# A graph network kernel: who makes the pick matrices, in what order the start runs, and narrower last matmuls

**Profiler page.** The page is one execution under the profiler, slowest core; times in us unless marked ns, Lnnn a source line. Parts: engine busy times, 40 slices in busy tenths (PEclk is TensorE's granted clock), DMA queues, the critical chain, the costliest instruction groups (busy, mean ns, idle before and its releaser), DMA issues. The chain is left out here.

```text
span 2323.9 us, 30180 instructions
## 1 busy us (share of the span) xinstructions
PE 1826.9 (79%) x9970; PEld 1385.6 (60%) x9970; DVE 1367.8 (59%) x2502; ACT 580.7 (25%) x1196; POOL 1302.5 (56%) x1300
## 2 busy tenths in 40 slices
PE   3329465499789998899977778878999898898894
PEld 3218354388789997888865545435765346564363
DVE  7992010012744555533355367999378996579995
ACT  0100000000354453455544423222311002211015
POOL 2777777777776777777100135672545723456631
PEclk8759687799899999999988889999999999999997
DMA  8774213134355553555531356896567853667722
GB/s 339 304 281 148 85 57 114 49 122 142 103 159 145 146 147 98 138 146 141 149 115 32 115 207 251 286 326 231 180 213 248 274 199 103 203 224 264 267 63 71
DMA packets 173342, 400.01 MB, mean 172 GB/s; under 512 B 46165, under 2 KB 80006, under 8 KB 169750
## 3 DMA queue, kind: packets, MB, share of 16 engines
q1 hardware_dynamic: 124358, 333.20, 42.9%
q0 software_dynamic: 48848, 65.06, 9.9%
HBM read 268.92 MB, written 129.21 MB: 171 GB/s over the span
## 5 line engine op out<-in xcount | busy, mean ns | idle before, releaser
L1889 PE MATMUL bank<-o_ring,h_parts 126*128 126x392 bf16 x3600 | 653.8, 333 | 87.0 <-DVE XA L1265 53.0
L742 POOL DMA_INDIRECT rings<-pool_in,list_src x408 | 405.9, 995 | 423.3 <-DVE rings L1277 208.1
L1889 PEld LDWEIGHTS bank<-o_ring,h_parts 126*128 126x128 bf16 x3600 | 339.4, 98 | 378.5 <-DVE XA L1265 125.2
L716 POOL DMA_INDIRECT places_and_list<-il_val,il_idx x392 | 429.2, 1095 | 135.8 <-issue 133.0
L1265 DVE TENSOR_TENSOR XA<-bank,XA 128x784 f32<-128x784 f32 x456 | 435.5, 966 | 64.2 <-PE bank L1889 63.8
L657 POOL DMA_INDIRECT adjacency<-total,place_i x392 | 377.4, 963 | 131.8 <-issue 117.6
L1042 DVE TENSOR_TENSOR lo_ring<-a_ring,hi_ring 128x640 fp32r<-128x640 f32 x250 | 204.3, 826 | 265.7 <-ACT x_hi_ring L1468 261.0
L1749 PE MATMUL bank<-hi_ring,x_hi_ring 128*128 128x320 f32 x1000 | 234.2, 316 | 26.8 <-DVE lo_ring L1042 18.2
L1462 ACT ACTIVATE hi_ring<-a_ring 128x640 fp32r<-128x640 f32 x250 | 184.3, 737 | 228.9 <-DMA a_ring<-adjacency 199.7
L1751 PE MATMUL bank<-lo_ring,x_hi_ring 128*128 128x320 f32 x1000 | 231.7, 313 | 0.0
L1753 PE MATMUL bank<-hi_ring,x_lo 128*128 128x320 f32 x1000 | 231.2, 313 | 0.0
(11 more groups left out here) (273 smaller groups left out, 1910.8 us busy)
## 6 DMA issues: line engine op xcount, KB each, us to landing
a_ring<-adjacency SPq DMA_DIRECT2D x315, 320.0 KB
running_max<-rings SPq DMA_DIRECT2D x102, 512.0 KB, 3.8
adjacency<-AT SPq DMA_DIRECT2D x25, 1600.0 KB, 5.5
o_ring<-picks SPq DMA_DIRECT2D x50, 784.0 KB, 6.3
o_ring<-places SPq DMA_DIRECT2D x25, 784.0 KB, 7.6
picks<-o_ring SPq DMA_DIRECT2D x25, 784.0 KB, 6.0
a_ring_b<-adjacency SPq DMA_DIRECT2D x60, 320.0 KB, 4.9
h_rows<-pool_in SPq DMA_DIRECT2D x75, 125.0 KB
```

Source lines behind the costliest of these rows:

```text
L716: pool.indirect_dma_start(out=IL, out_offset=bass.IndirectOffsetOnAxis(ap=il_idx[:, t:t + 1], axis=0), in_=il_val[:, t:t + 1], in_offset=N ...
L742: pool.indirect_dma_start(out=g_ring[:, u, :], out_offset=None, in_=H[l], in_offset=bass.IndirectOffsetOnAxis(ap=list_src[:, t:t + 1], axis=0)
L1889: last = pe.matmul(out[o], h_parts[0:ROWS, m % H_SLOTS, part, f * P:(f + 1) * P], o_ring[0:ROWS, m % O_SLOTS, cols[o]], start=part == 0 an ...
```

**Starting point.**

| | before |
| --- | --- |
| median of 3 runs | 2328.08 us |
| the profiled execution's own time | 2325.77 us |
| span of its trace | 2323.9 us |
| TensorE matmul (PE) busy | 1826.9 us, 79% |
| VectorE (DVE) busy | 1367.8 us, 59% |
| GpSimd (POOL) busy | 1302.5 us, 56% |
| ScalarE (ACT) busy | 580.7 us, 25% |
| scatter of the edges, L657, POOL | 392 instructions, 377.4 us busy, 963 ns each |
| picks' matmuls, L1889, PE | 3600, 653.8 us busy |
| high and low parts' matmuls, L1749, L1751, L1753, PE | 1000 each, 234.2, 231.7, 231.2 us busy |
| chunks' maximum, L1265, DVE | 456, 435.5 us busy, 966 ns each |
| the picks' comparison, L1285, DVE (3136 elements, bf16) | 25, median 967 ns |
| the picks' shift, L1577, ACT (3136 elements, bf16) | 25, median 2892 ns |

**Reference program.**

```python
# N = 3125 nodes, E = 50000 edges sorted by dst, D = 256, all float32
edge_index = jnp.stack([src, dst])
# layer 0: x @ W0, then segment_sum over src of w * support[dst], + bias
x = _layernorm(x + _L0_gnn_ref(x, edge_index, edge_weight, ...))
# layer 1: relu(concat[x, A x] @ W + b);  layer 2: (1 + eps) x + A x, two dense + batch norm + relu
x = _layernorm(x + _L1_gnn_ref(x, src, dst, edge_weight, ...))
x = _layernorm(x + _L2_gnn_ref(x, src, dst, edge_weight, ...))
# layer 3: three times a max over the neighbours
def _pool_max(h, edge_src, edge_dst):
    pooled = jax.ops.segment_max(h[edge_src], edge_dst, num_segments=N)
    cnt = jax.ops.segment_sum(jnp.ones((edge_dst.shape[0],), h.dtype), edge_dst, num_segments=N)
    return jnp.where((cnt > 0)[:, None], pooled, jnp.zeros((), h.dtype))
h1 = relu(x @ Wp1.T + bp1); p1 = _pool_max(h1); x = relu(concat[x, p1] @ Wm1.T + bm1)
p2 = _pool_max(x); y2 = relu(concat[x, p2] @ Wm2.T + bm2); x = _layernorm(y2 + x)
p3 = _pool_max(x); y3 = relu(concat[x, p3] @ Wm3.T + bm3); x = _layernorm(y3 + x)
x = _layernorm(x + that)
```

**Patch.** ScalarE makes the picks of the third pool and all later ones alone, in two passes: the distance to the own number (Abs), then 1 minus that, cut off at 0 (Relu). The unit matrix in bfloat16 for the count is made on VectorE from a running count, one row of which a small transfer turns into a column. SyncE writes 2 zero tiles instead of 5 ahead of the input, the list's fills come right after the input, and the scatter's usual branch stands first. `GROUPS0` has 8 groups whose last two have one tile each. In layers 1 and 2 the second half of the last column group is 248 columns wide in the matmuls instead of 320.

```diff
...
 NG = NT // GT
 GC = GT * P
 PIECE = GC // 2
+LAST_PIECE = -(-(N - (NG - 1) * GC - PIECE) // 8) * 8
 SLOTS0 = 2 * GT
 BLOCKS, CB = 28, 14
...
 BACK = FAR - 1
 PADS_PER_NODE = 3
-GROUPS0 = [range(0, 5), range(5, 10), range(10, 15), range(15, 20), range(20, 23), range(23, NT)]
+GROUPS0 = [range(0, 5), range(5, 10), range(10, 14), range(14, 18), range(18, 21), range(21, 23), range(23, 24), range(24, NT)]
 AROUND = BACK + CB + BACK
 QUARTERS = 4
...
 H_SLOTS = 4
 R_SLOTS = 4
+
+BY_SCALAR = 2
 HUGE = float(2 ** 120)
 LAYERS3 = 3
...
             eng.sem_inc(tick[name], 1)
         EARLY, LATE = range(2), range(2, GT)
-        AHEAD = GT
+
+        AHEAD = 2
         N_WEIGHT_LOADS = len(weights) - 1 + len(rows) + len(cols)
         Z = {"L1": 0, "prep": 1}
...
             sp.dma_start(dstH[:, :], halo(dst_flat, BACK + CH + FAR)).then_inc(halo_in, 16)
             sp.dma_start(srcH[:, :], halo(src_flat, BACK + CH)).then_inc(halo_in, 16)
+
+            sp.wait_ge(counted, 1)
+            sp.dma_start(own_no[:, :], count[0:1, :], allow_slow_non_contiguous=True
+                         ).then_inc(own_no_in, 16)
             sp.dma_start(dst_b[:, :, :], dst_blocks.rearrange("p (b e) -> p b e", b=BLOCKS)).then_inc(edges_in, 16)
             sp.dma_start(src_b[:, :, :], src_blocks.rearrange("p (b e) -> p b e", b=BLOCKS)).then_inc(edges_in, 16)
             sp.dma_start(w_b[:, :, :], w_blocks.rearrange("p (b e) -> p b e", b=BLOCKS)).then_inc(edges_in, 16)
-            sp.dma_start(eps1[:, :], eps.rearrange("(a b) -> a b", a=1).to_broadcast([P, 1])).then_inc(eps_in, 16)
+            sp.dma_start(eps1[:, :], eps.rearrange("(a b) -> a b", a=1).to_broadcast([P, 1])).then_inc(edges_in, 16)
             sp.wait_ge(zeros_ready, 1)
             sp.dma_start(A_rows[NP:NP + 1, :].rearrange("o (p c) -> (o p) c", p=P), AT[:, 0, 0:NT]).then_inc(a_zeroed[0], 16)
...
                 if t == AHEAD:
                     full = N // P
-                    sp.wait_ge(x_zero, 1)
+                    sp.wait_ge(fills_ready, 1)
                     sp.dma_start(XA[:, 0:full, :], x[0:full * P, :].rearrange("(t p) d -> p t d", p=P)).then_inc(x_in, 16)
                     sp.dma_start(XA[0:N - full * P, full, :], x[full * P:N, :]).then_inc(x_in, 16)
                     sp.dma_start(W0s[:, :, :], weights[0][1]).then_inc(w0_in, 16)
-                    for c in range(AHEAD // GT):
-                        sp.wait_ge(a_zeroed[c], 16 * (GT + (c == 0)))
+                    sp.wait_ge(fills_ready, 2)
+                    sp.dma_start(IL[0:CELLS, :].rearrange("(p c) o -> p (c o)", p=P), empty[:, :]).then_inc(il_zeroed, 16)
+                    sp.dma_start(IL[LIST0:LIST0 + CAP, :].rearrange("(p c) o -> p (c o)", p=P), pad_keys[:, :]).then_inc(il_zeroed, 16)
+                    for g, cell in enumerate((CELLS, LIST0 + CAP)):
+                        sp.dma_start(IL[cell:cell + 1, :], guards[0:1, g:g + 1]).then_inc(il_zeroed, 16)
+                    sp.wait_ge(a_zeroed[0], 16 * (AHEAD + 1))
                     sp.sem_inc(tiles_zero, AHEAD)
                 if t > AHEAD:
-                    sp.wait_ge(a_zeroed[(t - 1) // GT], 16 * ((t - 1) % GT + 1))
+                    sp.wait_ge(a_zeroed[(t - 1) // GT], 16 * ((t - 1) % GT + 1 + (t <= GT)))
                     sp.sem_inc(tiles_zero, 1)
                 sp.dma_start(A_rows[t * P:(t + 1) * P, :], AT[:, 0, :]).then_inc(a_zeroed[t // GT], 16)
-            sp.wait_ge(fills_ready, 1)
-            sp.dma_start(IL[0:CELLS, :].rearrange("(p c) o -> p (c o)", p=P), empty[:, :]).then_inc(il_zeroed, 16)
-            sp.dma_start(IL[LIST0:LIST0 + CAP, :].rearrange("(p c) o -> p (c o)", p=P), pad_keys[:, :]).then_inc(il_zeroed, 16)
-            for g, cell in enumerate((CELLS, LIST0 + CAP)):
-                sp.dma_start(IL[cell:cell + 1, :], guards[0:1, g:g + 1]).then_inc(il_zeroed, 16)
             for l in range(LAYERS3):
                 fill = AT[:, 0, 0:D].rearrange("p (h n) -> p h n", h=FH) if l < 2 else RT[:, :, 0:P]
                 sp.dma_start(S[l][NONE_ROW:NONE_ROW + P, :].rearrange("p (h n) -> p h n", h=FH), fill).then_inc(zero_row_in, 16)
...
                 pool.wait_ge(scattered[b % S_TURNS], 16 * CB * (b // S_TURNS + 1))
                 pool.sem_inc(blocks_done, 1)
-            with pool.If(serial):
-                scatter_serially()
-                pool.sem_inc(blocks_done, BLOCKS)
-                take_list()
-                for l in range(LAYERS3):
-                    gather_list(l)
-                    pool_serially(l)
-            with pool.Else():
+            with pool.If(fast):
                 for b in range(BLOCKS):
                     zeroed(b)
                     for t in range(b * CB, (b + 1) * CB):
...
                 for l in range(LAYERS3):
                     gather_list(l)
                     list_ends(l)
+            with pool.Else():
+                scatter_serially()
+                pool.sem_inc(blocks_done, BLOCKS)
+                take_list()
+                for l in range(LAYERS3):
+                    gather_list(l)
+                    pool_serially(l)
         @block.vector
         def _(v):
...
+            v.wait_ge(pool_const, 1)
+            v.tensor_tensor_scan(count[:, :], ones[:, :], ones[:, :], 0.0, ALU.mult, ALU.add).then_inc(counted, 1)
             v.wait_ge(halo_in, 32)
             link(v.tensor_scalar(pool_lo[:, :], srcH[:, :], float(BY_TILE), None, ALU.mult))
             v.tensor_scalar(pool_hi[:, :], pool_lo[:, :], TILE_SHIFT + 1, None, ALU.logical_shift_right)
...
                                         op0=ALU.add, op1=ALU.max))
             link(v.scalar_tensor_tensor(out=pool_key[:, :], in0=dstH[:, 0:BACK + CH], scalar=float(NPOOL), in1=pool_of[:, :],
                                         op0=ALU.mult, op1=ALU.add))
+            v.wait_ge(counted, 1)
+            v.wait_ge(own_no_in, 16)
+            v.tensor_scalar(ident_b[:, :], count[:, :], own_no[:, 0:1], None, ALU.is_equal).then_inc(ident_ready, 1)
             piece = CH // QUARTERS
             for q in range(QUARTERS):
                 own = pool_key[:, BACK + q * piece:BACK + (q + 1) * piece]
...
             v.wait_ge(reach_ready, 1)
             link(v.tensor_scalar(reach[0:1, 0:BLOCKS], reach_all[0:1, 0:BLOCKS], 1.0, 1.0, ALU.mult, ALU.add))
             v.tensor_copy(reach_i[:, 0:BLOCKS], reach[0:1, 0:BLOCKS])
-            v.tensor_copy(reach_i[:, BLOCKS:BLOCKS + 1], reach_all[0:1, BLOCKS:BLOCKS + 1]).then_inc(flag_ready, 1)
+            v.tensor_scalar(reach_i[:, BLOCKS:BLOCKS + 1], reach_all[0:1, BLOCKS:BLOCKS + 1], -1.0, 1.0, ALU.mult, ALU.add).then_inc(flag_ready, 1)
             for g, ks in enumerate(GROUPS0):
                 last = v.tensor_scalar(need[:, g, :], reach_all[0:1, BLOCKS + 1:], -float(ks[-1]), None, ALU.is_ge)
...
                 return X.rearrange("p (h n) -> p h n", h=FH)
             def pick(s):
+
+                if POOL_OF[s] >= BY_SCALAR:
+                    return
                 v.wait_ge(picks_moved, s + 1)
                 v.tensor_scalar(o_ring[:, s % O_SLOTS, :], o_ring[:, s % O_SLOTS, :], 0.0, None, ALU.is_equal).then_inc(picks_built, 1)
...
                 last.then_inc(r_ready, 1)
-            act.wait_ge(pool_const, 2)
-            act.activation(ident_b[:, :], ident[:, :], ACT.Copy).then_inc(ident_ready, 1)
             act.wait_ge(quarter_summed, QUARTERS)
             for t in range(NT):
                 if 4 * D * (t + 1) > 2 * BACK * (CH // 2):
...
                     slot = n % O_SLOTS
                     own = neg_other if s != POOLS[POOL_OF[s]][0] else neg_own
                     act.wait_ge(picks_in[slot], 16 * (n // O_SLOTS + 1))
-                    act.activation(o_ring[:, slot, :], o_ring[:, slot, :], ACT.Identity, bias=own[:, 0:1]).then_inc(picks_moved, 1)
+                    if POOL_OF[s] < BY_SCALAR:
+                        act.activation(o_ring[:, slot, :], o_ring[:, slot, :], ACT.Identity, bias=own[:, 0:1]).then_inc(picks_moved, 1)
+                    else:
+
+                        act.activation(o_ring[:, slot, :], o_ring[:, slot, :], ACT.Abs, bias=own[:, 0:1]).then_inc(picks_moved, 1)
+                        act.wait_ge(picks_moved, s + 1)
+                        act.activation(o_ring[:, slot, :], o_ring[:, slot, :], ACT.Relu, scale=-1.0, bias=ones[:, 0:1]).then_inc(picks_built, 1)
                 act.wait_ge(rows_in[n % R_SLOTS], rows_of(n))
                 if n >= H_SLOTS:
                     act.wait_ge(chunk_ready, used_by(n - H_SLOTS))
...
                     for j in range(GT):
                         pe.wait_ge(split_ready, m * GT + j + 1)
                         first, final = k == 0 and j == 0, k == NG - 1 and j == GT - 1
-                        a_hi = [hi_ring[:, j, o * PIECE:(o + 1) * PIECE] for o in range(2)]
-                        a_lo = [lo_ring[:, j, o * PIECE:(o + 1) * PIECE] for o in range(2)]
+
```

(22 more changed lines are left out.)

**Effect.** Faster: a run takes 0.61% less time than it did.

The changed kernel takes 2314.38 us (median of 10 runs, 2305.79 to 2320.08) against 2328.78 us for the kernel before (10 runs, 2322.1 to 2333.47): a ratio of 0.9939, 95% interval 0.9925 to 0.9952. That is 14.4 us less by the medians. The profiled execution took 2316.54 us, with a span of 2314.8 us.

The account below looks back on a forecast made before the run. Four stages each had their own limit: GpSimd's start, VectorE's normalization, TensorE in the aggregations, and busy VectorE or the pick chain in the pools. -10 - 3 - 8 - 10 + 17 = -14 us, from 2328 to 2314 us, range 2302 to 2326.

Parts of the forecast that it names:

- The start: Before GpSimd's first scatter, released by VectorE's ranking: third quarter some 8 us earlier, perhaps 2 us more; -10 us, carried to the end.
- a danger to its gain: First scatter held by GpSimd's own code loading or branch, not the ranking; part of the 2338 us case, slower 0.04.
- The groups at the scatter's end: At the scatter's end TensorE's one-tile last group begins about 3 us earlier, then VectorE's normalization sets the pace: -3 us.
- The 248-column matmuls: Layers 1 and 2 aggregations, TensorE always busy: 150 matmuls each, 30 ns less each; up to -9 us, counted -8 us.
- The single-tile pools: First pooling layer, VectorE busy 19.32 of 20 us: 14 picks of 0.97 us go, but DMA is at 0.94; -10 us.
- The two-tile pools: Paired pools wait for new picks: chain about 4.6 us longer for pools 2, 3, 4 and 2.4 us for 5; +17 us.

Follow-up runs that it names:

- the new start alone: Kernel before plus unit matrix from VectorE, 2 zero tiles ahead, fills after the input, usual branch first; old groups, widths and picks: 2315.56 us, ratio 0.9947.
- the unit matrix alone: Kernel before with only the unit matrix made on VectorE and two semaphores joined to others to make room: 2326.57 us against 2329.81 us, ratio 0.9982.
- the eight profiles: One profile each of the kernel before (2328.78 us), the changed kernel (2314.38 us) and the six experiment kernels.

**Why the prediction was right.**

The forecast was 2314 us (2302 to 2326), the measured time 2314.38 us. The main cause of the 14.4 us is the earlier start of GpSimd's scatter, 50.66 to 38.56 us, on an engine that then works without a break to 533.6 us and on whose last block everything after it waits. With the new start alone the kernel took 2315.56 us against 2327.47 us for the kernel before on the same chip (ratio 0.9947); with everything but the new start it took 2327.49 us against 2329.81 us (ratio 0.9981). All the rest together thus gave 2 to 4 us, its gains and its cost nearly cancelling.

- The start was put at -10 us, 8 of them by the unit matrix on VectorE and 2 by fewer zero tiles and the branch. It gave -12.1 us, and the split was off: the first block's places, which VectorE ranks, came 6.8 us earlier, and the gap between them and the scatter shrank by 5.3 us. That the ranking alone released the first scatter was read wrongly: the row named it, though the places had been ready 5.6 us before. GpSimd was late by itself: it took its branch at 39.9 us and ran the next instruction only at 45.1 us, when the places were ready too, and needed until 50.66 us from there. In the new order the next instruction follows the branch within 0.1 us, and the rest is done before the places come. With the old order of the branch alone put back the gap is 3.6 us and not 0.3, so the branch makes 3.3 us of it, and the other 2 us go with SyncE's order. The forecast had set the code's loading or the branch down as a danger to its gain; it was there, and the new order took it away. With the unit matrix alone the scatter starts at 44.51 us, and the kernel took 2326.57 us against 2329.81 us, a difference at the edge of the noise.
- The groups at the scatter's end were put at -3 us. From the last scatter to layer 1's first matmul it is 59.5 us before and 57.4 us after; in the eight profiles, 55.8 to 57.8 us with the new groups and 58.5 to 59.6 us with the old ones. Direction and size hold, though no run changed the groups alone.
- The 248-column matmuls were put at -8 us. Layer 2's last column group took 1166.72 - 1127.32 = 39.4 us, before 1185.36 - 1141.09 = 44.3 us: -4.9 us, what 150 matmuls shorter by 0.03 us each can give (4.5 us). Layer 1's took 45.1 us, before 45.6 us. This is the step that was over-sized: TensorE was taken as always busy, but in this group it waits for VectorE, which makes the low part behind 3.4 us of the normalization. With narrower matmuls TensorE came to that wait sooner and stood 2.51 us and not 1.28 us, and the granted clock was 0.52 for the 3.5 us behind it (838.5 to 842 us), where in the kernel before it stayed at 1.00 behind the shorter wait. Over the profiles, both layers' aggregations took 571.9 to 576.4 us with the narrow matmuls and 578.9 to 582.2 us without, 7 us less in the mean.
- The single-tile pools were put at -10 us. They took 158.2 us, before 170.7 us: -12.5 us for 14 picks (the 0/1 matrices) of 0.97 us each on VectorE. The transfers, which I had thought would take a part back, moved 357 GB/s at a share of 0.99 where they had moved 329 GB/s at 0.94.
- The two-tile pools were put at +17 us; pools 2 to 5 took 115.1 us, before 99.3 us: +15.9 us, in the four pools +4.7, +3.6, +6.5 and +1.1 us, where 4.6 for each of the first three and 2.4 for the last had been counted. The chain was read rightly: the slots of a two-tile pool come free only when the pool two before has ended, then come the transfer, ScalarE's passes for one tile and then the other, and VectorE, which waits in order, keeps TensorE from going on. Its length went from 10.2 to 14.9 us. The Trainium skill, "ScalarE: Activation LUTs", section "What ACT_TABLE_LOAD costs", gives 280 ns and 0.833 ns for each element; that is an estimate of 2.89 us for 3136 elements, and the trace agrees with 2.89 to 2.91 us. With VectorE's comparison in the two-tile pools and ScalarE's passes from the sixth pool on, the kernel took 2302.47 us, ratio 0.9899 against 0.9939: the mixed choice is the better one by some 9 us by the ratios, 12 us by the medians.

The terms were mostly right in direction and near in size, but that the sum came out within 0.4 us is luck. The start and the single-tile pools gave more than was counted and the widths less; executions of the changed kernel differ by 14 us; and in the one that was profiled the stages behind the first pass took 705.2 us, before 701.9 us, in code that the change does not touch (698.4 to 705.2 us over the eight profiles).

**What to carry to other kernels.**

Look for the engine that works without a break once begun, and take what stands before its first instruction seriously: 12 us at the start of the scatter reached the end nearly whole, while the 12.5 us saved on busy VectorE in the single-tile pools were given back by a longer chain in the two-tile pools ahead of them. Before work is moved from a fast engine to an idle slow one, ask in each stage whether the engine is short of time or the chain is: the same edit gave 12.5 us where VectorE was busy and cost 15.9 us where everything waited for the pick, so let it act only in the first. A releaser in a row is the last event that the profile knows, so compare its end with the start it is said to release; behind a gap of microseconds look for another cause, here in the rows of the engine's own sequencer. And narrower work on one engine only brings it sooner to the engine that it waits for: see in each stage which one ends last.

**What the runs showed of the hardware that I had not expected.**

- GpSimd stood still for 5.1 to 5.6 us behind a branch whose taken path lay behind a long one that is jumped over (four profiles, the kernel before from 39.9 to 45.1 us), with two packets of instructions arriving meanwhile; with the taken path first it was less than 0.1 us (four profiles). It moved the first scatter 3.3 us away from its places (gap 3.6 us against 0.3 us).
- SyncE's second load of the input was issued in 7.82 us with 2 zero tiles ahead of it, and in 19.83 us with 5 (with the unit matrix alone, also behind 5, in 20.77 us). I read it as the issuing engine being held by what is queued.
- The granted clock was 0.52 for the 3.5 us behind a 2.51 us wait of TensorE, which had been busy 15.99 of the 16 us from 820 to 836 us, and 1.00 behind a wait of 1.28 us.
- DMA moved 357 GB/s over a 20 us window of the single-tile pools, at a share of 0.99, while VectorE stayed busy 18.87 of 20 us.
